# Three attention layers on one core: the product with the values one lot later in steps of two heads per lot

### What is the reference?

```python
q = (xn @ Wq).reshape(b, n, HEADS, DIM_HEAD).transpose(0, 2, 1, 3)
kv = xn @ Wkv
k, v = (kv[..., :DIM_HEAD], kv[..., DIM_HEAD:])
...
sim = jnp.einsum('bhid,bjd->bhij', q, k) * SCALE
sim = sim + attn_bias
sim = jnp.where(causal, neg, sim)
attn = jax.nn.softmax(sim, axis=-1)
out = jnp.einsum('bhij,bjd->bhid', attn, v)
out = out.transpose(0, 2, 1, 3).reshape(b, n, HEADS * DIM_HEAD)
return ln(out @ Wout, g_out)
```

### What does the change do?

Lots have the index i, heads are counted on through a layer as units, and `last_unit(i)` is the last head of lot i. Before, the product of a lot j comes with the first lot whose last unit is at least five beyond that of j. After, it is seven units for a j of two heads, and still five for a j of one. In a narrow step the products of the four groups stood with the lots of heads 8 and 12 of the step and of heads 0 and 4 of the next one; they now stand with those of heads 10 and 14, and 2 and 6. The third and fourth group of step 3 go from heads 0 and 4 of the wide step 4 to heads 2 and 6. The lines behind the last step still use the old lag, since the last step is wide.

```diff
+AV_LAG_NARROW = 7
...
+def values_due(i):
+
+    at_unit = {j: last_unit(j) + (AV_LAG_NARROW if lot(j)[1] == 2 else AV_LAG) for j in range(max(0, i - 16), i + 1)}
+    return [j for j, unit in at_unit.items() if last_unit(i - 1) < unit <= last_unit(i)]
...
                         scores(layer, i)
                         for j in due(i, T_LAG):
                             probs_transposed(layer, j)
-                        for j in due(i, AV_LAG):
+                        for j in values_due(i):
                             if last_unit(j) % GROUP == GROUP - 1:
                                 times_values(layer, j)
```

### Where does the old version spend its time?

The page is one execution under the profiler, slowest core; times in us unless marked ns, Lnnn a source line. Parts: engine busy times, 40 slices in busy tenths (PEclk is TensorE's granted clock), DMA queues, the critical chain, the costliest instruction groups (busy, mean ns, idle before and its releaser), DMA issues.

```text
span 654.9 us, 13852 instructions
## 1 busy us (share of the span) xinstructions
PE 613.3 (94%) x4190; PEld 458.7 (70%) x4190; DVE 492.6 (75%) x1758; ACT 473.8 (72%) x1345; POOL 322.3 (49%) x388
## 2 busy tenths in 40 slices
PE   6988889999999999898999999999898999999997
PEld 2557667777787778666777777777666677777775
DVE  3665377786776967888888797777888888788764
ACT  1523687878768687678877868787778976878763
POOL 3142254355344253687666455362777666546200
PEclk8898999999999999999999999999999999999999
DMA  6820315999987001500000000000000000000000
GB/s 136 225 80 2 94 36 155 174 105 216 197 121 258 2 2 36 223 3 1 1 1 2 1 2 2 2 1 2 1 2 5 6 6 2 6 6 0 6 2 8
DMA packets 26919, 34.81 MB, mean 53 GB/s; under 512 B 4816, under 2 KB 15440, under 8 KB 26848
## 3 DMA queue, kind: packets, MB, share of 16 engines
q1 hardware_dynamic: 21424, 25.01, 11.6%
q10 hardware_dynamic: 5424, 8.93, 10.7%
HBM read 25.03 MB, written 8.91 MB: 52 GB/s over the span
## 4 chain that ended last, share of the span: by engine, by line
PE 69%; ACT 12%; DVE 8%; issue 8%; SPq 1%; DMA 1%; POOL 0%; POOLq 0%; DVEq 0%; ACTq 0%
PE bank L1223 55%; PE bank L1409 11%; ACT probs L701 4%; DVE probs L1036 2%; ACT probs_t L715 2%; ACT q_stack L684 2%; PE bank L1451 1%; ACT o_t L692 1%; DVE o_t L1073 1%; ACT q_raw L675 1%; DMA bias<-in_sw_up 1%; PE bank L1457 1%; ACT xn_t L663 0%; ACT bias L626 0%; DVE neg_max L1036 0%
## 5 line engine op out<-in xcount | busy, mean ns | idle before, releaser
L1036 DVE CUSTOM_DVE_ANT_0 probs<-bank,bias,neg_null 128x128 f32<-128x128 f32 (+3 forms) x384 | 202.8, 547 | 88.2 <-PE bank L1223 82.7
L701 ACT ACTIVATE probs<-probs,neg_max 128x128 f32<-128x128 f32 (+3 forms) x384 | 215.7, 565 | 50.8 <-DVE neg_max L1036 49.0
L715 ACT COPY probs_t<-bank 128x512 f32<-128x512 f32 (+2 forms) x240 | 122.7, 513 | 73.5 <-PE bank L1409 72.9
L1223 PE MATMUL bank<-keys,q_stack 128*128 128x128 f32 (+3 forms) x384 | 153.8, 412 | 1.7 <-issue 1.3
L1409 PE MATMUL bank<-ident,probs 128*128 128x128 f32 x960 | 152.4, 273 | 0.8 <-ACT probs_t L715 0.3
L1223 PE MATMUL bank<-probs_t,values 128*64 128x256 f32 x960 | 124.8, 389 | 11.9 <-DVE o_t L1073 6.9
L1409 PEld LDWEIGHTS bank<-ident,probs 128*128 128x128 f32 x960 | 116.1, 140 | 18.7 <-issue 2.4
L1223 PE MATMUL bank<-keys,q_ones 128*128 128x128 f32 (+3 forms) x384 | 119.2, 322 | 0.0
L1223 PEld LDWEIGHTS bank<-probs_t,values 128*64 128x64 f32 x960 | 61.0, 136 | 48.9 <-issue 19.8
L1223 PEld LDWEIGHTS bank<-keys,q_stack 128*128 128x128 f32 x384 | 73.6, 192 | 29.6 <-issue 25.5
L1223 PEld LDWEIGHTS bank<-keys,q_ones 128*128 128x128 f32 x384 | 73.3, 191 | 10.8 <-issue 10.8
(11 more groups left out here) (156 smaller groups left out, 886.3 us busy)
## 6 DMA issues: line engine op xcount, KB each, us to landing
rel_bias<-m_bias ACTq DMA_DIRECT2D x2, 4096.0 KB, 48.2
bias<-rel_bias SPq DMA_DIRECT2D x2, 4096.0 KB, 14.3
bias<-in_attn_bias SPq DMA_DIRECT2D x1, 4096.0 KB, 40.4
bias<-in_attn_bias SPq DMA_DIRECT2D x1, 3072.0 KB, 28.7
bias<-in_attn_bias SPq DMA_DIRECT2D x1, 2048.0 KB, 9.5
bias<-in_attn_bias SPq DMA_DIRECT2D x1, 1024.0 KB, 12.1
w_q<-in_w_q SPq DMA_DIRECT2D x1, 1024.0 KB, 5.3
x_res<-in_x SPq DMA_DIRECT2D x2, 256.0 KB, 6.6
```

What stands on the lines that cost most here:

```text
L701: act.activation(probs[:, i % RING, cols], probs[:, i % RING, cols], ACT.Exp, bias=neg_max[:, s % BATCH, h:h + 1], scale=-1.0, accum_out=s ...
L715: act.copy(probs_t[:, i % T_RING, 0:n * w], probs_t_bank[i % 2][:, 0:n * w]).then_inc(copied_scalar, 1)
L1036: dve.tensor_tensor_reduce(probs[:, i % RING, cols], scores_ps[i % 2][:, cols], part[:, h, :], -1.0, neg_null[:, s % BATCH, h:h + 1], ALU. ...
L1223: return pe.matmul(to, stationary, moving, start=start, stop=stop, skip_group_check=True)
```

### What were the times without the change?

| | |
|---|---|
| time, median of 3 runs | 657.1 us (653.84 to 658.11) |
| the profiled execution | 656.72 us, span 654.9 us |
| TensorE matmul busy | 613.3 us, 94% of the span |
| VectorE busy | 492.6 us, 75% |
| ScalarE busy | 473.8 us, 72% |
| GpSimd busy | 322.3 us, 49% |
| chain that ended last | TensorE 69%, ScalarE 12%, VectorE 8%, issue 8% |
| products with the values | 960 matmuls, 124.8 us busy, 11.9 us idle before them |

### What happened to the run time?

The kernel now needs 3.9% more time.

The changed kernel takes 681.4 us (679.9 to 683.7, 3 runs) against 657.1 us before: a ratio of 1.039, 95% interval 1.036 to 1.043, slower by 24.3 us. The prediction was 651.6 us.

A forecast was written before the change was run, and what follows sets the result against it. The prediction took TensorE's in-order queue to bound the narrow steps, with only idle time able to change. Its terms, 10 + 3 - 5 - 2.5 = 5.5 us less, gave 651.6 us, range 647 to 657.

The forecast's parts named there:

- TensorE's in-order queue sets the pace of the narrow steps: Steps with two heads per lot, widths 128 and 256: TensorE is 94% busy over the span, 69% of the last-ending chain.
- So only idle time can change: In 12 narrow steps each probabilities-values product moves one lot back in TensorE's queue; nothing is removed or added.
- The wait removed ahead of the first group's product, 10 us: Lot of heads 8 and 9: idle 6.9 us for normalised output, 5.1 for copied probabilities; 10 us removed, including earlier scores.
- the strongest way to the other side: Lot-8 wait only moves to the keys' transposes (0.75 us left of 1.12), y wait new: about 3 us slower, 660 us.
- The wait for the transposed input, 3 us removed: Third group's product lands before the key and value projection, which waits 4.7 us for transposed input; 3 us counted.
- The new wait for y, 5 us in the 256-wide steps: Lot of heads 12 and 13: product no longer covers the wait for y; 0.85 us new in six steps, 5 us.
- ScalarE holding back 2.5 us: In the narrow steps ScalarE, nearly full, holds back a further 2.5 us, an estimate.

### Why was the prediction wrong?

The forecast was 651.6 us, 5.5 less than before; the changed kernel takes 681.4 us.

**Main cause.** The change slowed the kernel by 24.3 us, mainly because TensorE's clock fell to half speed behind a wait that the product with the values had covered. With the mean granted clocks of all timed runs, about 19 us (27.9 - 8.5) are clock loss. In the profiled executions it is 22.3 us of 23.2 us of span, of which 18.8 us lie inside the attention layers, and 17.1 of these right behind the wait at the first transposes of the queries. With that wait filled by products that nobody reads, the changed kernel took 667.1 us in place of 681.4, with 17 us less clock loss, while y, the result of the output projection whose bank these transposes need, arrived no earlier. With the product of the second group of four heads alone moved the kernel took 677.2 us; with that one alone kept in its old place it took 658.7 us. Left in its lot and only put behind the first transposes of the queries, it made the kernel before take 673.9 us.

**What bounds the kernel.** The forecast said that TensorE's in-order queue sets the pace of the narrow steps, and the runs bear that out. "So only idle time can change" is the step that failed. The same 4190 matmuls took 22.1 us more busy time, while idle time grew by 1.1 us: behind the new waits part of them ran on half the clock (eight transposes of the queries took 1.97 us in place of 1.08).

**The wait removed ahead of the first group's product, 10 us.** The forecast took most of the waits for the normalised output and the copied probabilities as saved. Their 12.0 us did vanish, but 7.6 us of waits behind ScalarE's reciprocal copies came up one piece further back in the queue, at the transposes of the null weights and of the keys; net 4.4 us. The prediction named just this, a wait that only moves to the keys' transposes, as the strongest way to the other side, priced it at 0.75 of 1.12 us, and did not put it into the sum. It holds about as priced (7.6 of 12.0 us), so this term was some 6 us too high.

**The wait for the transposed input, 3 us removed.** Its size was right: 4.7 us became 1.8. But with the second group's product kept in place, 6.1 us of new waits stood just ahead of the input's transposes, so this gain too depends on what else is in the queue.

**The new wait for y, 5 us in the 256-wide steps.** The mechanism was found and its size was low: 8.0 us (9.9 - 1.9). The forecast of 0.85 us for a 256-wide step came true in the first layer (0.85 us twice), while in the other two it was 1.17 to 1.20 us; and the 128-wide steps, for which nothing was added, waited up to 1.32 us. In the trace of one of those, VectorE's 128x8 multiplication for the null weights takes 1.09 us, against a median of 0.167 us, while a GpSimd operation on the queries runs beside it (279.89 to 281.16 us), and the logits and the copy of y stand behind it in VectorE's queue. In a 256-wide step of the second layer it is the same: the scores end at 325.18 us, but the multiplication, 1.09 us long, lets the first logits start only at 325.54:

```profile
324.53 1.09 DVE L1072 TENSOR_TENSOR null_w<-null_p,r_denom 128x8 f32<-128x8 f32 x1
...
325.54 0.47 DVE L1043 CUSTOM_DVE_ANT_0 probs<-bank,bias,neg_null 128x256 f32<-128x256 f32 x1
```

**What that wait does to the clock.** The forecast put it at nothing, without a reason; it is absent from the sum and from the range. It is worth 14.3 us by the time that the filler gave back, and about 19 us by the granted clocks, out of 24.3. The trace of before gave a hint of it: after falls in the stage ahead of the layers the clock was 1.00 in every later window, so a change that moves TensorE's idle stretches could only lose there. The size could not be read from it, as its waits of up to 1.18 us inside the layers had no fall behind them. The prediction's strongest way to the other side, at 660 us, had the moved wait and the new one in it and was 21 us short for the same reason. With the clock taken out nothing was won either, as the next paragraph shows.

**ScalarE holding back 2.5 us.** The forecast called ScalarE nearly full in these steps; in the second layer's 256-wide steps of the kernel before it was busy 83% of the time (17.38 of 21 us and 18.25 of 22 us). No row gives the 2.5 us and no run isolates them. The rest of the time, apart from clock loss, grew by 5.4 us in the timed runs (652.0 against 646.6) and by half a microsecond in the profiled ones, where 5.5 us less had been forecast; which wait makes up the difference is open.

**Still open.** These runs do not settle which waits bring the clock down. In the changed kernel both waits of 1.32 us in 128-wide steps were followed by a fall, and so were two of 0.78 us; of the four of 1.17 to 1.20 us in 256-wide steps only one was. With the second group's product alone moved, a wait of 0.78 us in one 128-wide step had no fall behind it and one in another had. The clock loss of the kernel with only the second group moved ranged from 18.8 to 27.2 us between executions. The kernel before had a wait of about 1.1 us in 11 of its narrow steps and no fall inside the layers.

### What carries over to other kernels?

When a piece of work moves in the queue of a TensorE-bound kernel, look at what it covered where it stood, not only at what it waits for where it stood: here the one product that covered a wait for another engine's result was worth 20 us, and the three others together cost 1.7 us. Where the granted clock is at its full level throughout, a new idle stretch of TensorE can cost more than its length: here 8 us of new waiting went with 24 us of time, but in the 256-wide steps alone 6.2 us of it went with 4.5 us. A cheap test for it is a filler of the length of the wait, in a bank that nobody reads; if the kernel gets faster with more work and its clock loss shrinks, the clock was what cost, and the filler has to be sized from its own row in the trace.

### What did the runs show of the hardware?

- The granted clock of TensorE fell from 1.00 to 0.50 some 2 us behind a wait of 1.32 us, and stayed there while TensorE was busy without a gap, from about 284 to 291 us. The six falls inside the layers cost 1.7 to 5.1 us each, 18.8 us together. The waits just ahead of them were 0.69 to 1.32 us long, and waits of up to 1.20 us stood elsewhere without a fall.
- TensorE's busy share did not show it: 94% before and after, with 24 us between them.
- A 128x128 product of 32-bit floats written once shows as two matmuls in the trace; ten of them took 2.40 us and five 1.28 us.
- VectorE's 128x8 multiplication took 0.167 us as a median of 48 and up to 1.10 us where it overlapped a GpSimd operation on 128x512; this was so in the kernel before, too.
